# Stores of projected rows on ScalarE's queue, paced first gathers, and a sort record of 16-bit pieces in a graph layer

### Which function is being tuned?

```python
xn = layernorm(x)
agg = segment_sum(edge_weight[:, None] * xn[dst], src, 3125)     # over the edges
x = x + (agg @ gnn_W.T + gnn_b) + linear_attention_block(xn)     # 8 heads, elu + 1, own W1/W2
x = x + mixture_of_experts(layernorm(x))                         # 16 experts, two per node
```

### Which lines change?

The stores of y rows are issued by ScalarE's queue in place of SyncE's. The edge loads of 127 rows are split into 112 and 15. A record is seven bfloat16 fields: node and gathered row are each split into the multiple of 64 and the rest, the weight into three bfloat16 pieces; marks, one-hot rows and records become bfloat16, with the innermost index over 8 edge columns, and the pieces are added up again when the list is read. GpSimd adds x and bias to agg tile by tile, 50 instructions in place of 10. The first group's gathers wait two by two for the sums of keys. The first prefix stands behind all projections, and the first group's reordering between the keys.

```diff
@@ -36,10 +36,12 @@
     BINS = NT
     CROSS = BINS - 1
     STEPS = GT + CROSS
-    FIELDS = 3
+    FIELDS = 7
+    LOW = 64
     CH = 8
     CHUNKS = GE // CH
     GC = 4
+    EVEN = P - 16
     YS = 4
     BATCH = 8
     HOTS = 2 * BATCH
...
@@ -118,13 +121,18 @@
         relu_h = sb("relu_h", [P, HC, 2 * P])
 
         edge_i = sb("edge_i", [P, 2, COLS], I32)
-        edge = sb("edge", [P, FIELDS, COLS])
-        bin_f = edge_i[:, 1, :].bitcast(F32)
-        in_bin = sb("in_bin", [P, BINS, GE])
+        weight_in = sb("weight_in", [P, COLS])
+        edge_part = sb("edge_part", [P, 2, COLS], I32)
+        piece = sb("piece", [P, FIELDS, COLS], BF16)
+        bin_b = sb("bin_b", [P, COLS], BF16)
+        bin_no = sb("bin_no", [P, BINS, GE], BF16)
+        tile_of = sb("tile_of", [P, GT, CH], BF16)
+        in_bin = sb("in_bin", [P, BINS, GE], BF16)
         count = sb("count", [P, 1 + BINS * GE])
-        in_tile = sb("in_tile", [P, CH, GT])
-        record = [sb(f"record{k}", [P, CH, FIELDS, GT]) for k in range(2)]
-        in_slot = [sb(f"in_slot{k}", [P, CH, P]) for k in range(2)]
+        in_tile = sb("in_tile", [P, GT, CH], BF16)
+        record = [sb(f"record{k}", [P, FIELDS, GT, CH], BF16) for k in range(2)]
+        in_slot = [sb(f"in_slot{k}", [P, CH, P], BF16) for k in range(2)]
+        place_b = sb("place_b", [P, GE], BF16)
         place_i = sb("place_i", [P, 3, GE], I32)
         place_f = sb("place_f", [P, GE])
         ends = sb("ends", [BINS, 1])
...
@@ -137,6 +145,7 @@
         picked = [sb(f"picked{h}", [P, CROSS]) for h in range(2)]
         bin_of = [sb(f"bin_of{h}", [1, GT], I32) for h in range(2)]
         cross_row = [sb(f"cross_row{h}", [1, CROSS], I32) for h in range(2)]
+        parts = sb("parts", [P, 3, GT])
         gather_i = [sb(f"gather_i{h}", [P, GT], I32) for h in range(2)]
         listed = [sb(f"listed{h}", [P, 2, GT]) for h in range(2)]
         node, weight = [a[:, 0, :] for a in listed], [a[:, 1, :] for a in listed]
...
@@ -278,8 +287,9 @@
             for i in range(1, TURNS):
                 load_x(i)
             sp.wait_ge(edges_padded, 1)
-            for a, b in ((edge_i[:, 0, :], src), (edge_i[:, 1, :], dst), (edge[:, 2, :], edge_weight)):
-                sp.dma_start(a[0:P - 1, :], b[0:(P - 1) * COLS].rearrange("(p c) -> p c", c=COLS)).then_inc(edges_loaded, 16)
+            for a, b in ((edge_i[:, 0, :], src), (edge_i[:, 1, :], dst), (weight_in[:, :], edge_weight)):
+                for first, end in ((0, EVEN), (EVEN, P - 1)):
+                    sp.dma_start(a[first:end, :], b[first * COLS:end * COLS].rearrange("(p c) -> p c", c=COLS)).then_inc(edges_loaded, 16)
                 sp.dma_start(a[P - 1:P, 0:LAST_ROW], b[(P - 1) * COLS:E].rearrange("(p c) -> p c", p=1)).then_inc(edges_loaded, 16)
             for a, b in ((bias_row[:, 0, :], b2), (bias_row[:, 1, :], gnn_b)):
                 sp.dma_start(a, b.rearrange("(a c) -> a c", a=1).to_broadcast([P, C])).then_inc(biases_loaded, 16)
...
@@ -295,13 +305,6 @@
                     sp.dma_start(g1c[:, k:k + 1], g1[k * P:(k + 1) * P].rearrange("(p a) -> p a", a=1)).then_inc(weights_loaded, 16)
                     sp.dma_start(b1c[:, k:k + 1], b1[k * P:(k + 1) * P].rearrange("(p a) -> p a", a=1)).then_inc(weights_loaded, 16)
 
-            y_tiles = y_rows[0:(NT - 1) * P, :].rearrange("(t p) c -> p t c", p=P)
-            for i in range(NT // YS):
-                sp.wait_ge(y_kept, (i + 1) * YS)
-                half = (i % 2) * YS
-                sp.dma_start(y_tiles[:, i * YS:(i + 1) * YS, :], y_ring[:, half:half + YS, :]).then_inc(y_stored[i % 2], 16)
-            sp.wait_ge(y_kept, NT)
-            sp.dma_start(y_rows[(NT - 1) * P:N, :], y_ring[0:LAST, (NT - 1) % (2 * YS), :]).then_inc(y_stored[0], 16)
             sp.wait_ge(y_stored[0], 64)
             sp.wait_ge(y_stored[1], 48)
             sp.dma_start(w1[:, :, :], W1.rearrange(chunks, p=P)).then_inc(late_weights, 16)
...
@@ -404,6 +407,17 @@
                     act.wait_ge(y_stored[(t // YS) % 2], 16 * (t // (2 * YS)))
                 act.activation(y_ring[:, t % (2 * YS), :], bank[3 + t % 2][:, 0:C], ACT.Copy).then_inc(y_kept, 1)
 
+            y_tiles = y_rows[0:(NT - 1) * P, :].rearrange("(t p) c -> p t c", p=P)
+
+            def store_y(i):
+                if i < NT // YS:
+                    act.wait_ge(y_kept, (i + 1) * YS)
+                    half = (i % 2) * YS
+                    act.dma_start(y_tiles[:, i * YS:(i + 1) * YS, :], y_ring[:, half:half + YS, :]).then_inc(y_stored[i % 2], 16)
+                else:
+                    act.wait_ge(y_kept, NT)
+                    act.dma_start(y_rows[(NT - 1) * P:N, :], y_ring[0:LAST, (NT - 1) % (2 * YS), :]).then_inc(y_stored[0], 16)
+
             def exp_keys(t):
                 act.wait_ge(k_made, t + 1)
                 if t >= KC:
...
@@ -421,19 +435,19 @@
                     keep_turned(t)
                 if t >= 2:
                     keep_y(t - 2)
+                    if (t - 2) % YS == YS - 1 or t - 2 == NT - 1:
+                        store_y((t - 2) // YS)
                 if t in (2, 6, 10):
                     x_roots(2 + (t - 2) // 4)
-                if t in (20, 23):
-                    slot_hot(0, (t - 20) // 3)
             act.preload_act_table(ACT.Exp)
             for t in range(NT):
                 exp_keys(t)
-                if t in (1, 2):
-                    slot_hot(0, 1 + t)
-                if t == 6:
+                if t in (1, 3, 5, 7):
+                    slot_hot(0, t // 2)
+                if t == 13:
                     keep_list(0)
-                if t in (16, 17, 20, 22):
-                    slot_hot(1, (16, 17, 20, 22).index(t))
+                if t in (19, 20, 22, 24):
+                    slot_hot(1, (19, 20, 22, 24).index(t))
 
             def query_exp(i):
                 act.wait_ge(d_q, i + 1)
...
@@ -593,6 +607,8 @@
             pool.iota(tile_no[:, :], [[0, 1]], base=0, channel_multiplier=1, allow_small_or_imprecise_dtypes=True)
             pool.drain()
             pool.iota(bin_base[:, :], [[P, CROSS]], base=P, channel_multiplier=0, allow_small_or_imprecise_dtypes=True)
+            pool.iota(bin_no[:, :, :], [[1, BINS], [0, GE]], base=0, channel_multiplier=0, allow_small_or_imprecise_dtypes=True)
+            pool.iota(tile_of[:, :, :], [[1, GT], [0, CH]], base=0, channel_multiplier=0, allow_small_or_imprecise_dtypes=True)
             pool.iota(tile_start[:, :], [[P, GT]], base=0, channel_multiplier=0, allow_small_or_imprecise_dtypes=True)
             pool.drain().then_inc(consts_ready, 1)
             pool.iota(token[:, :, 0], [[0, NT]], base=0, channel_multiplier=1, allow_small_or_imprecise_dtypes=True)
...
@@ -603,11 +619,12 @@
             pool.wait_ge(biases_loaded, 32)
             pool.tensor_tensor(bias_row[:, 0, :], bias_row[:, 0, :], bias_row[:, 1, :], ALU.add)
             for i in range(TURNS):
-                own = slice(i * U, (i + 1) * U)
                 pool.wait_ge(xn_ready, i + 1)
-                pool.tensor_tensor(agg[:, own, :], agg[:, own, :], xn[:, own, :], ALU.add)
+                for t in range(i * U, (i + 1) * U):
+                    pool.tensor_tensor(agg[:, t, :], agg[:, t, :], xn[:, t, :], ALU.add)
                 pool.drain()
-                pool.tensor_tensor(agg[:, own, :], agg[:, own, :], bias_row[:, 0, :].unsqueeze(1).to_broadcast([P, U, C]), ALU.add)
+                for t in range(i * U, (i + 1) * U):
+                    pool.tensor_tensor(agg[:, t, :], agg[:, t, :], bias_row[:, 0, :], ALU.add)
             pool.drain().then_inc(base_ready, 1)
 
 
...
@@ -619,6 +636,8 @@
                 if g >= 2:
                     pool.wait_ge(rows_named, g)
                 for t in range(GT):
+                    if g == 0:
+                        pool.wait_ge(xk_added, min(9 + t // 2, NT))
                     if g >= 1 and (g - 1) * STEPS + STEPS * t // GT > 0:
                         pool.wait_ge(met, (g - 1) * STEPS + STEPS * t // GT)
                     pool.indirect_dma_start(rows[h][:, t, :], None, y_rows,
...
@@ -683,7 +702,7 @@
                 if k == 0:
                     pe.matmul(bins_of_tiles, ones[0:BINS, :], meets[:, :], start=True, stop=True)
                 for c in range(CH):
-                    last = pe.matmul(in_order, in_slot[k % 2][:, c, :], record[k % 2][:, c, :, :].rearrange("p f t -> p (f t)"),
+                    last = pe.matmul(in_order, in_slot[k % 2][:, c, :], record[k % 2][:, :, :, c],
                                      start=(k == 0 and c == 0), stop=(k == CHUNKS - 1 and c == CH - 1))
                 last.then_inc(reordered, 1)
 
...
@@ -745,26 +764,24 @@
                     turn_xn(t)
                 if t >= 2:
                     project_y(t - 2)
-                if t == 16:
-                    prefix(0)
+            prefix(0)
             pe.wait_ge(first_weights, 32)
             pe.wait_ge(y_kept, NT)
-            reorder(0, 0)
```

(112 more changed lines are left out.)

### Where does the old version spend its time?

The page is one execution under the profiler, slowest core; times in us unless marked ns, Lnnn a source line. Parts: engine busy times, 40 slices in busy tenths (PEclk is TensorE's granted clock), DMA queues, the critical chain, the costliest instruction groups (busy, mean ns, idle before and its releaser), DMA issues.

```text
span 1408.1 us, 21680 instructions
## 1 busy us (share of the span) xinstructions
PE 1167.0 (83%) x6831; PEld 1027.2 (73%) x6831; DVE 859.4 (61%) x1960; ACT 536.5 (38%) x1247; POOL 612.9 (44%) x584
## 2 busy tenths in 40 slices
PE   4268588989989989899899899872499999999990
PEld 3156486877867868778778787672399999999980
DVE  5642237888888888888888986776422222222225
ACT  2152275664855746648557464121111111111100
POOL 1805314565575664755756657000433333333320
PEclk9578699999999999999999999955599999999995
DMA  3222111222222222222222223020689999999958
GB/s 117 79 77 68 52 35 57 66 85 68 76 79 72 83 74 66 87 70 73 82 69 83 73 71 90 16 91 1 209 291 329 336 326 336 334 328 339 323 188 273
DMA packets 118282, 196.12 MB, mean 139 GB/s; under 512 B 13436, under 2 KB 67514, under 8 KB 118202
## 3 DMA queue, kind: packets, MB, share of 16 engines
q1 hardware_dynamic: 92090, 123.82, 26.3%
q0 software_dynamic: 26112, 71.34, 15.9%
HBM read 177.12 MB, written 17.99 MB: 139 GB/s over the span
## 4 chain that ended last, share of the span: by engine, by line
PE 52%; DVE 19%; issue 10%; DVEq 9%; SPq 4%; ACT 3%; DMA 2%; another core or an unknown queue 1%; ACTq 0%; POOL 0%; POOLq 0%
PE psum L971 16%; PE psum L981 8%; PE psum L895 5%; DVE agg L1198 4%; PE psum L905 4%; PE psum L686 3%; DVE agg L1204 3%; PE psum L712 2%; ACT in_slot L387 2%; PE psum L782 2%; PE psum L730 2%; SPq L283 2%; PE psum L834 1%; PE psum L927 1%; DVEq L1062 1%
## 5 line engine op out<-in xcount | busy, mean ns | idle before, releaser
L624 POOL DMA_INDIRECT arena<-y_rows,gather_i x416 | 443.1, 1065 | 370.0 <-PE psum L895 125.2
L895 PE MATMUL psum<-arena,hot 128*128 128x256 f32 x832 | 225.5, 400 | 14.0 <-issue 9.3
L1198 DVE TENSOR_TENSOR agg<-psum,agg 128x256 f32 x416 | 174.2, 419 | 50.7 <-PE psum L895 25.8
L473 ACT ACTIVATE arena<-arena,listed 128x256 f32<-128x256 f32 x416 | 175.0, 495 | 56.7 <-DMA arena<-y_rows,gather_i 56.6
L895 PEld LDWEIGHTS psum<-arena,hot 128*128 128x128 f32 x832 | 153.6, 197 | 51.3 <-issue 25.1
L971 PEld LDWEIGHTS psum<-arena 128*128 128x128 f32 x1536 | 181.2, 194 | 6.0 <-issue 4.0
L971 PE MATMUL psum<-arena 128*128 128x128 f32 x1536 | 182.7, 278 | 2.0 <-DVE arena L1517 2.0
L1524 DVE TENSOR_TENSOR arena<-psum,arena 128x512 f32<-128x512 f32 x64 | 44.3, 692 | 212.8 <-PE psum L971 209.7
L563 ACT ACTIVATE arena<-psum 128x512 f32<-128x512 f32 x64 | 38.2, 597 | 335.9 <-issue 187.4
L646 POOL DMA_INDIRECT chosen_rows<-arena,back_at x64 | 63.4, 990 | 220.6 <-DVE arena L1531 215.8
L387 ACT ACTIVATE in_slot<-iota,place_f 128x128 f32<-128x128 f32 x416 | 127.0, 388 | 64.9 <-DVE place_f L1066 53.1
(11 more groups left out here) (208 smaller groups left out, 1668.1 us busy)
## 6 DMA issues: line engine op xcount, KB each, us to landing
arena<-in_L_ffn_w_dram SPq DMA_DIRECT2D x144, 512.0 KB
xnT<-in_L_ffn_w_dram SPq DMA_DIRECT2D x48, 512.0 KB
arena<-y_rows,gather_i POOLq DMA_INDIRECT x416
arena<-chosen_rows SPq DMA_DIRECT2D x8, 640.0 KB, 8.9
y_rows<-w SPq DMA_DIRECT2D x6, 512.0 KB, 2.9
agg<-in_x_dram SPq DMA_DIRECT2D x4, 640.0 KB, 6.7
n_rows<-arena SPq DMA_DIRECT2D x4, 640.0 KB
out_dram<-agg SPq DMA_DIRECT2D x4, 640.0 KB
```

What stands on the lines that cost most here:

```text
L473: last = act.activation(rows[h][:, t, :], rows[h][:, t, :], ACT.Copy, scale=weight[h][:, t:t + 1])
L624: pool.indirect_dma_start(rows[h][:, t, :], None, y_rows, bass.IndirectOffsetOnAxis(ap=gather_i[h][:, t:t + 1], axis=0)).then_inc(gathered ...
L895: pe.matmul(bank_of(g, t // 2)[:, (t % 2) * C:(t % 2 + 1) * C], hot[:, n % HOTS, :], rows[h][:, t, :], start=True, stop=True).then_inc(met, 1)
L1198: dve.tensor_tensor(own, bank_of(g, t // 2)[:, (t % 2) * C:(t % 2 + 1) * C], own, ALU.add).then_inc(evicted, 1)
```

### What were the times without the change?

| what | before |
|---|---|
| median of three runs | 1409.22 us |
| the profiled execution: its time / its span | 1409.93 / 1408.1 us |
| TensorE busy (matmul) | 1167.0 us, 83% |
| VectorE busy | 859.4 us, 61% |
| ScalarE busy | 536.5 us, 38% |
| GpSimd busy | 612.9 us, 44% |
| mean granted TensorE clock | 0.913 |

### Did it help?

Slower: a run takes 1.9% more time than it did.

The changed kernel takes 1435.07 us (median of ten runs, 1428.85 to 1444.21) against 1409.38 us (1407.57 to 1410.56, ten runs) for the kernel before beside it: ratio 1.0186, 95% interval 1.0159 to 1.0214. It is slower by about 26 us, 1.6 to 2.1%, where 106 us less were forecast. Two of the ten runs, 1443.58 and 1444.21 us, count as slow runs; without them the median is 1433.72 us, 24 us above the kernel before. The profiled execution took 1422.17 us, less than any of the ten timed runs; its granted TensorE clock was 0.927, against 0.908 to 0.924 in those. So the trace shows about 12 us of the loss, and the medians 26.

What follows compares the result with a forecast made beforehand. The prediction took three serial gaps to bound the opening and TensorE, with VectorE close behind, the loop. It summed 1409 - 67 + 10 - 8 - 40 = 1304 us, took 1303, range 1272 to 1340.

Steps and rivals of the forecast that it cites:

- The step that failed: Loop reordering on TensorE: half the instructions in 16 bits, an estimated 3.5 us per group against 7.8.
- forecast 40 us shorter: Thirteen-group loop: of 47 us saved, about 40 should reach the end, because VectorE is close behind.
- 40 of 47 us saved on TensorE: Loop: 4.3 us per group over eleven groups is 47 us, of which about 40 should reach the end.
- the forecast 2: Records and tile marks on VectorE in the loop: at twice the rate per element, about 2 us off per group.
- forecast 65 us shorter: Opening up to the first summed group: 67 us gained, 10 given back, about 8 from cheaper reordering.
- The three gaps: Opening, in series: ScalarE's 20.5 us store wait, TensorE's 20.5 us first-count wait, unpaced first gathers; 67 us together.
- forecast 8 us cheaper: Opening: cheaper reordering matmuls return about 8 us.
- the 10 us given back: Opening: 10 us lost to longer splitting of the edges on VectorE and its sharing with GpSimd.
- the third of them: Opening: TensorE busy only 4.83 of 20 us during unpaced first gathers; pacing should remove most, some 26 us.
- The way to a slower kernel that was named: Paced gathers still starve TensorE and seven-field products run at the old rate, so VectorE sets the loop; near 1415 us.
- its chance of 3%: Whole kernel: chance 0.03 of slower, beside 0.95 faster and 0.02 the same.

Runs made afterwards that it cites:

- the opening's part alone: Kernel before with ScalarE stores, split edge loads, tile-wise adds, paced first gathers, later first prefix and new first-sort order, old 32-bit record; 1338.85 us, ratio 0.9474.

### Why was the prediction wrong?

The main cause: the changed kernel's reordering matmul reads its 224 columns of 16-bit data 16 bytes apart, and so each costs TensorE 416 ns; the 416 of them took 173.1 us, where the 832 instructions of the 32-bit record took 104.5. With the same columns 8 bytes apart they took 91.5 us and the kernel 1372.74 us in place of 1435.07. That is 62 of the 96 us that the 16-bit record costs; the rest came with the cheaper marking of bins, the longer reading of the sorted list and a part that no run isolated.

- The step that failed: "in 16 bits I expect half the instructions and, with 224 columns in place of 96, an estimated 3.5 us per group". The instructions halved. A group's 32 matmuls took 13.3 us (32 x 416 ns), against 7.8 before. The estimate counted columns and did not look at where they lie, though the diff shows it: the old matmul read a contiguous record, the new one an index with edge columns innermost. At 4 bytes the matmul took 122 ns, 3.9 us per group, so the estimate was near for columns close together. The Trainium skill, SBUF — State Buffer, in "Door 1: The DMA port swizzle (why `[64,N]` ≈ `[32,N]`)", tells of 16-byte lines, of a penalty for each access that crosses to a new line, and says that one may stride for free as far as 8 bf16. The measurement differs for TensorE's moving operand, where neither 8 nor 16 bytes were free: 0.54, 0.98 and 1.86 ns per column at 4, 8 and 16 bytes, and it decides.
- The loop, from the first to the last matmul that sums gathered rows, was forecast 40 us shorter and came out 71.2 us longer (699.9 to 771.1 us). Halving the step brings back 37.7 of these (a loop of 733.4 us). Of the other 33.5, the 16-bit bin marks put alone into the kernel with the old record cost 19.2 us, and the longer reading of the sorted list 9.6 (15.4 and 7.1 by the medians of the kernels). The prediction put both at nothing without a reason: it added up busy time, and in this loop an operation shorter by 0.4 us came with a longer wait of TensorE, 6.9 us in all, and with 8.7 us more for the matmuls right behind that wait, which compute the queries of the dense block (one such group of eight ran at a granted clock of 0.56 and took 3.50 us, where most took 1.99 without the cheaper marking).
- That 40 of 47 us saved on TensorE would reach the end is not shown either way. In the one run whose reordering was near the forecast (3.9 us per group, columns 4 bytes apart), VectorE's products took 103.1 us in place of 57.2 and the loop 763.6.
- VectorE's products were judged rightly in kind: the seven fields ran at more than twice the 32-bit rate per element (1792 elements in 1.10 us, 0.61 ns each, where 256 took 0.43, 1.66 each). Products and tile marks take 5.6 us per group (4 x 1.10 and 4 x 0.30) against 6.8, 1.2 us off for the forecast 2. The Trainium skill, VectorE: DVE Perf Modes, in "What auto-detection actually checks", has a doubled rate for a two-source operation whose tensors are all 16-bit with steps of one; this trace agrees (800 marks in 0.56 us, 0.98 before in 32 bits).
- The opening was forecast 65 us shorter and came out 58.7 us shorter (first summed group at 147.8 us, 206.5 before). The three gaps that the forecast counted are gone or small: ScalarE no longer waits for the stores, TensorE waits 4.5 us for the first count in place of 20.5, and it is busy 17.9 of 20 us while the first gathers run, where it had 4.8. What each of the three edits gained was not measured by itself. That the sum came near is in part luck, since two of its terms were off. The reordering in the opening, forecast 8 us cheaper, took back about 15: the first summed group starts at 147.8 us with the columns 16 bytes apart and at 132.5 with 8. And the 10 us given back for splitting the edges into pieces were not seen: with the opening's part alone, which makes no pieces, it starts at 133.1 us. That is 73.4 us earlier than in the kernel before, where the three gaps were counted at 67. For the third of them 26 us were counted, though the stretch read for it shows 15.2 us of idle TensorE in 20.
- The way to a slower kernel that was named, a TensorE starved by the gathers and products at the old rate, did not come about. The slower side had its chance of 3% for another reason than the one that came; the cost lay on the engine that was taken to be relieved.
- Taken alone, the opening's part, with the old 32-bit record, makes the kernel 1338.85 us, ratio 0.9474 [0.9443, 0.9504] to the kernel before. The 16-bit record costs the 96 us between that and 1435.07.

### What carries over to other kernels?

When a layout is changed so that one engine works on neighbouring elements, look at how the other engine then reads the same tile: here VectorE's marks and products gained about 1.2 us per group, and TensorE's reads of the record, 16 bytes apart, lost 5.5. A layout between the two (columns 8 bytes apart, VectorE's operands in runs of four) was better than either end: it took 1372.74 us, where 16 bytes took 1435.07 and 4 bytes 1402.4, and it cost VectorE only 61.7 in place of 57.2 us. In a loop where TensorE is busy for 91% and VectorE for 84% of the time (the kernel with the opening's part alone), busy time saved on one is not time saved: put in alone there, a shorter marking of the bins made the loop 19 us longer and the kernel 15. And a wait of TensorE can cost more than its length: look also at the granted clock of the matmuls behind it.

### What did the runs show of the hardware that was not expected?

- A matmul's time by the step between its moving 16-bit columns: 122, 220 and 416 ns for 224 columns at 4, 8 and 16 bytes. With the columns side by side the fastest took 259 ns from start to end, as with 4 bytes.
- A 16-bit product of 1792 elements on VectorE took 1.10 us when written side by side, and 9.10 us when each element was written 448 bytes from the one before. In that run GpSimd's issue of a gather also took 1.91 us in place of 1.07; that the long products are the reason is a guess.
- With VectorE's operands in runs of two elements a product of 448 elements took 0.56 us, 1.25 ns each; in runs of four, 896 elements took 0.64, 0.71 ns each.
- Eight query matmuls took 3.50 us at a granted clock of 0.56, right after TensorE had stood idle for 3.51 us, and 1.99 us in seven of eleven groups of a kernel where that idle time was 1.26 to 2.69 us.
- While the first group's gathers ran unpaced, TensorE had 4.83 us of work in 20; paced two by two by the sums of keys, they ran beside 17.91 us of it. The rest of the opening was changed as well, so that pacing is the reason is likely and not shown.
